# Two batches of edges divided 96 and 64 columns, and later targets scaled by VectorE

### What does this kernel compute?

```python
row, col = (edge_index[0], edge_index[1])          # dst, src
W = jnp.zeros((OUTDIM, INDIM)).at[row, col].add(nnz_weight)
return x @ W.T + bias                              # x: layernorm of the nodes
```

### What does the change do?

The batches get 96 and 64 columns (12 and 8 blocks of chunks) and 128 and 96 slots (16 and 12 slot blocks); the sums are 160 columns and 224 slots as before. From slot block 6 on, VectorE multiplies the eight targets of a block by their weights in one instruction, instead of ScalarE in eight. TensorE turns a tile ahead of the products of a block in every block, where batch one had it behind them. The rest of the diff addresses the tiles by column and slot instead of by batch.

```diff
-BJ = EJ // BATCHES
+BJ = (96, 64)
...
-WS = 112
+WS = (128, 96)
 STEP = 8
-CHUNK_BLOCKS = BJ // STEP
-SLOT_BLOCKS = WS // STEP
+CHUNK_BLOCKS = [n // STEP for n in BJ]
+SLOT_BLOCKS = [n // STEP for n in WS]
+LATE = 6
...
+        slots_at = lambda n, a: at_slot[:, n % 2, 0:STEP * WS[a]].rearrange("p (k s) -> p k s", k=STEP)
+        values_at = lambda n, a: value[:, n % 2, 0:STEP * 2 * WS[a]].rearrange("p (k v s) -> p k v s", k=STEP, v=2)
...
             def one_hots_of_slots(a, i):
...
-                after(dve, scaled, STEP * n)
-                nc.vector.tensor_tensor(target, spread(sorted_row[:, a, 0, cols], 2, SB),
-                                        spread(iota_ps[:, 0:SB], 1, STEP), ALU.is_equal).then_inc(targets, 1)
+                after(dve, scaled, STEP * min(n, LATE))
+                after(dve, scaled_late, n - LATE)
+                one_hot = nc.vector.tensor_tensor(target, spread(sorted_row[:, 0, cols], 2, SB),
+                                                  spread(iota_ps[:, 0:SB], 1, STEP), ALU.is_equal)
 
                 after(dve, products, STEP * (n - 1))
-                nc.vector.tensor_tensor(source[:, n % 2, :, :], spread(sorted_row[:, a, 1, cols], 2, RC),
+                if n < LATE:
+                    one_hot.then_inc(targets, 1)
+                else:
+                    link(one_hot)
+                    nc.vector.tensor_tensor(weighted[:, n % 2, :, :], target, spread(sorted_weight[:, cols], 2, SB),
+                                            ALU.mult).then_inc(scaled_late, 1)
+                nc.vector.tensor_tensor(source[:, n % 2, :, :], spread(sorted_row[:, 1, cols], 2, RC),
                                         spread(iota_ps[:, 0:RC], 1, STEP), ALU.is_equal).then_inc(sources, 1)
...
-            for i in range(1, SLOT_BLOCKS):
-                if i <= CHUNK_BLOCKS:
-                    weigh_chunks(1, i - 1)
-                weigh_slots(0, i)
-                take_products(0, i - 1)
-                if i == FIRST_TILE:
+            for n in range(sum(SLOT_BLOCKS)):
+                if 1 <= n <= CHUNK_BLOCKS[1]:
+                    weigh_chunks(1, n - 1)
+                if n < LATE:
+                    weigh_slots(n)
+                if n >= 1:
+                    take_products(n - 1)
+                t = n - FIRST_TILE
+                if t == 0:
                     act.wait_ge(shifts, 1)
...
+                if 0 <= t < NT:
+                    normalise(t)
+                if 1 <= t <= NT:
+                    take_turned(t - 1)
+            take_products(sum(SLOT_BLOCKS) - 1)
...
-            multiply(0, 0)
-            for i in range(1, SLOT_BLOCKS):
-                if i <= CHUNK_BLOCKS:
-                    move_chunks(1, i - 1)
-                multiply(0, i)
-                if FIRST_TILE <= i:
-                    turn(i - FIRST_TILE)
-            for i in range(SLOT_BLOCKS):
-                if i + SLOT_BLOCKS - FIRST_TILE < NT:
-                    turn(i + SLOT_BLOCKS - FIRST_TILE)
-                multiply(1, i)
+            for n in range(sum(SLOT_BLOCKS)):
+                if 1 <= n <= CHUNK_BLOCKS[1]:
+                    move_chunks(1, n - 1)
+                if 0 <= n - FIRST_TILE < NT:
+                    turn(n - FIRST_TILE)
+                multiply(n)
```

More of the change, by code:

```diff
@@ L44 @@
 CLASSES = (D // P) * (D // RC)
-WS = 112
+WS = (128, 96)
 STEP = 8
-CHUNK_BLOCKS = BJ // STEP
-SLOT_BLOCKS = WS // STEP
-assert (BJ * EP + CLASSES * (P - 1)) // P <= WS and WS % STEP == 0 and BJ % STEP == 0
+CHUNK_BLOCKS = [n // STEP for n in BJ]
+SLOT_BLOCKS = [n // STEP for n in WS]
+LATE = 6
+assert sum(BJ) == EJ and all((j * EP + CLASSES * (P - 1)) // P <= w and j % STEP == 0 and w % STEP == 0 for j, w in zip(BJ, WS))
 class Shared:
@@ L304, in prepare @@
         key = sb("key", [EP, EJ])
-        so_far = scratch[0:EP, 3 * STEP * SB:3 * STEP * SB + CLASSES * BJ]
-        member = scratch[0:EP, 3 * STEP * SB + CLASSES * BJ:3 * STEP * SB + CLASSES * BJ * 3 // 2].bitcast(F16)
+        cells = scratch[0:EP, 3 * STEP * SB:8 * STEP * SB]
+        so_far_of = [cells[:, 0:CLASSES * n] for n in BJ]
+        member_of = [cells[:, CLASSES * n:CLASSES * n * 3 // 2].bitcast(F16) for n in BJ]
         cube = lambda ap: ap.rearrange("p (c j) -> p c j", c=CLASSES)
@@ L315, in prepare @@
         owner = sb("slot_owner", [P, BATCHES])
[L316 to L321, removed]
-        at_lane = sb("at_lane", [EP, 2, STEP, P])
[L323 to L327, removed]
+        slot_class = sb("slot_class", [1, sum(WS)], I32)
+        position = sb("position", [EP, EJ])
+        position_i = sb("position_i", [EP, EJ], I32)
+        lane = sb("position_lane", [EP, EJ])
+        slot = sb("position_slot", [EP, EJ])
+        whole_i = class_i
+        at_lane = sb("at_lane", [EP, 2, STEP, P])
+        at_slot = sb("at_slot", [EP, 2, STEP * max(WS)])
+        value = sb("slot_value", [EP, 2, STEP * 2 * max(WS)])
+        sorted_i = sb("sorted_key_i", [P, 3, sum(WS)], I32)
+        sorted_row = sb("sorted_row", [P, 2, sum(WS)])
+        sorted_weight = sb("sorted_weight", [P, sum(WS)])
         target = scratch[:, 0:STEP * SB].rearrange("p (k e) -> p k e", k=STEP)
@@ L379, in prepare @@
         FIRST_TILE = NT // 2 + 2
+        scaled_late = sem("late_targets_weighted")
         OWNERS = 2 * BATCHES * CLASSES
+        first_column = [0, BJ[0]]
+        first_chunk_block = [0, CHUNK_BLOCKS[0]]
+        first_slot = [0, WS[0]]
+        first_slot_block = [0, SLOT_BLOCKS[0]]
+        slots_at = lambda n, a: at_slot[:, n % 2, 0:STEP * WS[a]].rearrange("p (k s) -> p k s", k=STEP)
+        values_at = lambda n, a: value[:, n % 2, 0:STEP * 2 * WS[a]].rearrange("p (k v s) -> p k v s", k=STEP, v=2)
         block = ctx.enter_context(nc.Block())
@@ L413, in give_keys @@
             def give_keys(a, i):
-                n = a * CHUNK_BLOCKS + i
+                n = first_chunk_block[a] + i
                 pool.wait_ge(slots, n + 1)
                 after(pool, chunks, STEP * (n - 1))
-                cols = slice(i * STEP, (i + 1) * STEP)
-                keys = key[:, a * BJ + i * STEP:a * BJ + (i + 1) * STEP]
-                nc.gpsimd.tensor_tensor(value[:, n % 2, :, 0, :], at_slot[:, n % 2, :, :], spread(keys, 2, WS),
+                nc.gpsimd.tensor_tensor(values_at(n, a)[:, :, 0, :], slots_at(n, a), spread(key[:, n * STEP:(n + 1) * STEP], 2, WS[a]),
                                         ALU.mult).then_inc(keyed, 1)
@@ L423, in add_slots @@
                 for k in range(STEP):
-                    s = i * STEP + k
-                    g = a * WS + s
-                    owner_class = pool.value_load(slot_class[0:1, a, s:s + 1], min_val=0, max_val=CLASSES - 1)
+                    g = first_slot[a] + i * STEP + k
+                    owner_class = pool.value_load(slot_class[0:1, g:g + 1], min_val=0, max_val=CLASSES - 1)
                     pool.wait_ge(taken, g // 2 + 1)
@@ L433, in _ @@
             pool.wait_ge(keys_ready, 1)
-            for i in range(CHUNK_BLOCKS):
+            for i in range(CHUNK_BLOCKS[0]):
                 give_keys(0, i)
@@ L438, in _ @@
             pool.wait_ge(classes_ready, 1)
-            for i in range(1, SLOT_BLOCKS):
-                if i <= CHUNK_BLOCKS:
+            for i in range(1, SLOT_BLOCKS[0]):
+                if i <= CHUNK_BLOCKS[1]:
                     give_keys(1, i - 1)
@@ L446, in _ @@
                     nc.gpsimd.tensor_tensor(inverse[:], variance[:], half_power[:], ALU.pow).then_inc(inverses, 1)
-            add_slots(0, SLOT_BLOCKS - 1)
+            add_slots(0, SLOT_BLOCKS[0] - 1)
             pool.wait_ge(classes_ready, 2)
-            for i in range(SLOT_BLOCKS):
+            for i in range(SLOT_BLOCKS[1]):
                 add_slots(1, i)
@@ L471, in count_rows @@
             def count_rows(a):
-                link(nc.vector.tensor_tensor(cube(member), spread(class_f[:, a * BJ:(a + 1) * BJ], 1, CLASSES),
-                                             spread(c.iota[0:EP, 0:CLASSES], 2, BJ), ALU.is_equal))
-                link(nc.vector.tensor_tensor_scan(so_far, c.ones[0:EP, 0:1].broadcast_to([EP, CLASSES * BJ]), member,
+                so_far, member = so_far_of[a], member_of[a]
+                columns = slice(first_column[a], first_column[a] + BJ[a])
+                link(nc.vector.tensor_tensor(cube(member), spread(class_f[:, columns], 1, CLASSES),
+                                             spread(c.iota[0:EP, 0:CLASSES], 2, BJ[a]), ALU.is_equal))
+                link(nc.vector.tensor_tensor_scan(so_far, c.ones[0:EP, 0:1].broadcast_to([EP, CLASSES * BJ[a]]), member,
                                                   0.0, ALU.mult, ALU.add))
-                link(nc.vector.tensor_copy(ends[:, 1:CLASSES + 1], cube(so_far)[:, :, BJ - 1]))
+                link(nc.vector.tensor_copy(ends[:, 1:CLASSES + 1], cube(so_far)[:, :, BJ[a] - 1]))
                 nc.vector.tensor_tensor(row_total[:], ends[:, 1:CLASSES + 1], ends[:, 0:CLASSES], ALU.subtract
```

(84 more changed lines are left out.)

4 lines of the change are left out of this document (removed).

### Where does the old version spend its time?

How to read it: one execution, slowest core, us unless ns; L and a number is a source line. 1 busy time by engine, 2 the same in 40 slices (tenths; PEclk the granted TensorE clock), 3 DMA queues, 4 the chain that set the end, 5 groups by cost and what they waited for, 6 DMA issues and landing times. The chain is left out here.

```text
span 1822.9 us, 25309 instructions
## 1 busy us (share of the span) xinstructions
PE 1493.4 (82%) x6811; PEld 918.9 (50%) x6861; DVE 1129.6 (62%) x2293; ACT 613.1 (34%) x1855; POOL 839.7 (46%) x1041
## 2 busy tenths in 40 slices
PE   2577766699992999999994757998999999679998
PEld 1566644344462444444443644666666666345554
DVE  8896334389961111112114857899888989379895
ACT  1367665301110000000001214666666667311110
POOL 2267667621103777672002337777777776000000
PEclk9888888899995999999997988999999999689999
DMA  8000000132215866666203212212222133200001
GB/s 322 1 1 1 1 1 1 40 116 58 67 28 184 297 220 222 213 209 218 102 23 118 72 45 61 58 58 57 54 57 58 58 53 40 110 9 12 35 23 44
DMA packets 61126, 152.41 MB, mean 84 GB/s; under 512 B 15737, under 2 KB 26992, under 8 KB 60918
## 3 DMA queue, kind: packets, MB, share of 16 engines
q1 hardware_dynamic: 28950, 91.81, 14.0%
q0 software_dynamic: 17664, 37.51, 8.9%
q10 hardware_dynamic: 14432, 22.16, 3.7%
HBM read 116.83 MB, written 34.43 MB: 83 GB/s over the span
## 5 line engine op out<-in xcount | busy, mean ns | idle before, releaser
L1124 PE MATMUL hidden_ps<-ixing_and_expert_weights,token_turned 128*128 x544 | 238.4, 596 | 0.4 <-issue 0.3
L1453 POOL DMA_INDIRECT left_of_edge<-left_rows,gather_index x200 | 192.3, 962 | 86.6 <-issue 47.2
L1082 POOL DMA_INDIRECT edge_rows<-edge_row,address x160 | 188.5, 1178 | 80.7 <-issue 67.9
L431 POOL TENSOR_TENSOR mix<-mix,ixing_and_expert_weights 128x256 f32 x224 | 162.4, 725 | 78.3 <-POOL mix L431 50.9
L692 PE MATMUL slot_product<-ixing_and_expert_weights 128*128 128x256 f32 x448 | 137.7, 455 | 73.6 <-ACT ixing_and_expert_weights L619 70.7
L1556 ACT ACTIVATE edge_value<-left_of_edge,edge_value 128x64 f32<-128x64 f32 x800 | 195.8, 336 | 0.1
L1198 DVE TENSOR_TENSOR expert_hidden<-hidden_ps,expert_bias 128x512 f32<-128x512 f32 x17 | 11.8, 691 | 260.1 <-PE hidden_ps L1124 260.1
L1124 PEld LDWEIGHTS hidden_ps<-ixing_and_expert_weights,token_turned 128*128 128x128 f32 x544 | 102.8, 192 | 124.2 <-issue 124.2
L692 PEld LDWEIGHTS slot_product<-ixing_and_expert_weights 128*128 128x128 f32 x448 | 95.2, 225 | 110.5 <-ACT ixing_and_expert_weights L611 57.8
L879 PE MATMUL node_product<-mix,ixing_and_expert_weights 128*128 128x512 f32 x320 | 143.8, 605 | 6.0 <-PEq L99 6.0
L1488 DVE TENSOR_REDUCE slot_best<-score_spread_ps 128x4 f32<-128x512 f32 x200 | 136.6, 684 | 4.7 <-PE score_spread_ps L1613 4.6
(11 more groups left out here) (320 smaller groups left out, 2701.8 us busy)
## 6 DMA issues: line engine op xcount, KB each, us to landing
ixing_and_expert_weights<-in_L_ffn_w SPq DMA_DIRECT2D x8, 4096.0 KB, 16.8
expert_weight<-in_L_ffn_w SPq DMA_DIRECT2D x8, 2048.0 KB, 9.9
token_rows<-mix SPq DMA_DIRECT2D x17, 512.0 KB, 14.0
slot_token<-token_rows ACTq DMA_DIRECT2D x17, 512.0 KB, 3.7
expert_rows<-expert_result ACTq DMA_DIRECT2D x17, 512.0 KB, 6.1
expert_bias<-in_L_ffn_b SPq DMA_DIRECT2D x16, 512.0 KB, 16.3
x_nodes<-in_x SPq DMA_DIRECT2D x9, 512.0 KB
out<-x_nodes SPq DMA_DIRECT2D x9, 512.0 KB
```

The lines of the kernel that those rows point to most:

```text
L431: nc.gpsimd.tensor_tensor(mine, mine, sums[:, g // 2 % 2, g % 2:g % 2 + 1, :], ALU.add).then_inc(added, 1)
L1082: pool.indirect_dma_start(out=edge_rows, out_offset=bass.IndirectOffsetOnAxis(ap=raw.address[:, j:j + 1], axis=0), in_=raw.row[:, j, :], i ...
L1124: ins = pe.matmul(hidden_ps[:, j, cols], token_turned[:, j, k, :], weight1[:, buffer, k, cols], start=(k == 0), stop=(k == KT - 1))
L1453: pool.indirect_dma_start(out=left[:, j, k, :], out_offset=None, in_=left_rows, in_offset=bass.IndirectOffsetOnAxis(ap=index[:, j, k:k + 1 ...
```

### How long did it take before?

| what | before |
|---|---|
| median of 3 | 1823.91 us |
| the profiled execution, its own time | 1824.89 us |
| span of the profiled execution | 1822.9 us |
| granted TensorE clock, mean | 0.924 |
| GpSimd adds into the matrix (L431), 224 | 162.4 us busy |
| ScalarE copies of products (L619), 112 | 582 ns each |
| ScalarE scaling of targets (L611), 224 | 68.4 us busy |
| TensorE transposes of tiles (L702), 80 | 13.9 us busy |
| first add, first add of slot block 16 | at 101.66 us and 262.55 us |

### What was expected?

The prediction took the slot sums, GpSimd's 224 in-order adds into the mixing matrix, to bound the kernel where the change acts. Its terms, +12 - 5 - 7 = 0, gave 1823 us, range 1815 to 1830.

### Did it help?

Change in run time: +2.7%.

The change made the kernel slower: 1873.91 us (median of 4 runs, 1870.11 to 1875.38) against 1823.88 (4 runs, one more than in the table of the kernel before), a ratio of 1.0271 with a 95% interval of 1.0253 to 1.0289.

A forecast was written before the change was run, and what follows sets the result against it.

The forecast's parts named there:

- that it has: Matrix stage: scaling leaves ScalarE from block six and costs VectorE 1.2 us, for which it has the time.
- The gaps between tile blocks: Matrix stage, GpSimd waiting for ScalarE: nine tile blocks keep about 1.5 us each; excess waits fall from 20 to 13, -7 us.
- The chain that was named: After ScalarE's last copy: normalising, half of the copy, eight transposes, a product pair and its copy, some 4.8 us against 3.4 in hand.
- the way to the slower side that the forecast gave as its strongest: TensorE's clock falls between short bursts, transposes and products double, gaps grow to some 2.3 us, 1830 us; slower overall 0.23.
- The later start: Before GpSimd's first add: twelve batch-one blocks at 256 columns instead of ten make about 45 us for 33, +12 us.
- The key products: On GpSimd's chain of adds: seven key products at about 1.45 us replace nine at 1.68, -5 us.

### Why was the prediction wrong?

The change was forecast to move nothing much, 1823 us with a range of 1815 to 1830, and it costs 50 us. Half of that, and the largest single part, comes from a place that the forecast did not look at. The other half lies in the stage that it did sum: a term that it did not have, and one that it mis-sized.

**Main cause: the loop of the attention on VectorE was moved in the instruction stream.** The forecast summed only the stage that the diff changes and took the rest of the kernel as fixed. The rest is fixed in its instructions, but not in their place. The late scaling adds 65 instructions to VectorE's stream ahead of the attention loop of 312. From then on, in five rounds, the first VectorE instruction of the round waits 4.1 to 4.5 us for issue (time in which it waits for nothing that the profile shows), 21.2 us together, the instruction queue carries 25 packets more of 8.2 KB, and the stretch of the gathers takes 477.4 us instead of 451.7. The kernel before with 65 do-nothing instructions at the end of VectorE's part of the matrix stage, where VectorE is idle, took 1848.2 us against 1823.3: +24.9 us. The changed kernel with 63 of them, which make the shift 128 instructions, took 1845.7 against 1873.9: -28.2 us. In the six kernels in which 1234 or 1362 instructions stand ahead of the loop, the gathers of the attention took 452 to 455 us, in the two with 1299 it was 477 and 481.

The Trainium skill, "Runtime: NRT & Kernel Launch", section "Instruction fetch mechanics", says that instructions are fetched ahead in order only: "A taken branch whose target isn't in the current 2-page window forces a DMA fetch of the target page before execution can continue". The traces agree in kind: the wait stands at the first instruction behind the loop's branch. The page has blocks of 16 KiB of 256 instructions, which by our estimate from these figures makes 64 bytes an instruction and 8 KB for 128 of them. The traces show packets of 8.2 KB on that queue, and a shift by 128 instructions restored the time.

**The slow adds: a term that the sum did not have.** The forecast said that the scaling costs VectorE 1.2 us a block "that it has". VectorE had the time, but 22 of GpSimd's adds did not stay as they were: an add of 0.73 us that met one of these multiplications took up to 1.76, and the busy time of the 224 adds, all of it on the path, rose from 162.4 to 179.9 us. With the weights read from PSUM instead of SBUF, and nothing else changed (both kernels with the 63 do-nothing instructions), the adds took 162.5 us for 178.9, and the kernel 15.0 us less. The forecast looked at whether an engine was busy and not at what it shares with the engine on the path.

The Trainium skill, "SBUF — State Buffer", section "Who interferes with whom", says of VectorE (DVE) that "a DVE instruction with two SBUF inputs contends with a GpSimd instruction that reads SBUF". The trace agrees: the one-hot instructions of VectorE, 2.28 us long with one input in PSUM, leave the adds at 0.72 us. The section calls the shared pair of ports an exclusive lock, so by it an add that comes second is held until the multiplication ends and then runs. The trace agrees here too: each of the 22 long adds ended 0.58 to 0.59 us behind the end of a multiplication, whenever it had started, and a multiplication that started while an add was running took up to 1.77 us instead of 1.23.

**The gaps between tile blocks: a term that was mis-sized.** The forecast had the waits beyond the normal spacing fall by 7 us, because nine gaps of about 1.5 us would remain of the wait for ScalarE. They hardly fell: the wait for ScalarE is 27.0 us for 26.9, and the nine gaps come to 21.0 us, five of them 2.6 to 3.0. The chain that was named is right: normalise, copy, transpose, first products, copy. Its size was right for a tile that met TensorE at full clock. The forecast had 4.8 us for it and 3.4 us of adds in hand. At a granted clock of 1.00 the chain took 4.6 us, eight transposes 1.07 of them, and with 4.0 us of adds in hand, one of them a slow one, the gap was 0.60 us. At a granted clock of 0.59, mostly the lower of the two levels, 1.2 GHz for 2.4, it took 5.9 us against 3.3 in hand, the eight transposes 1.94 and the first pair of products 1.6 up to its copy, and the gap was 2.64 us; TensorE had stood idle for 5.2 us before.

Five of the ten tiles had transposes of 1.94 us, where three had about 1.9 before the change. The mean clock of 190 to 280 us hardly differs, 0.84 before, 0.83 after and 0.81 with the tiles behind the products, so what differs is which work falls into the slow part and who waits for it. This is the way to the slower side that the forecast gave as its strongest, with 7 us for it, and it came true in part. With the tiles turned behind the products, again beside the changed kernel with 63 do-nothing instructions, the wait for ScalarE fell from 26.1 to 6.6 us and the kernel by 18.3 us. The late scaling by itself does help here: with ScalarE scaling all targets and the rest as changed, that wait was 32.3 us instead of 26.1 to 27.0.

**The later start: right.** Forecast +12 us, measured +11.0. With the columns divided 80 and 80, and again 63 do-nothing instructions on both sides, the first add came back to 101.2 us and the kernel was 10.8 us faster.

**The key products: right.** These are GpSimd's products with the keys of batch two, which stand between its adds. Forecast -5 us for seven of 1.45 us instead of nine of 1.68. A key product of batch two takes 1.47 us in the trace, so 10.3 us replace 15.1. It is the one gain of the division, and with the columns divided 80 and 80 the stretch of the adds was only 2.6 us longer.

The sum of what was measured, by the traces: +11.0 for the later start; +17.5 for the slow adds, -4.8 for the key products and about -0.9 for the rest of the chain, together the +11.8 between first and last add; +25.7 in the attention loop; +0.2 elsewhere. That is 48.7 us, the difference of the two spans.

Left open: whether it is the number of 8 KB packets over which a loop of 312 instructions lies that decides, or where it lies in a larger block. Places 0, 65 and 128 behind the old one were run, and these three do not tell the two apart. Of the 25.7 us in the attention 21.2 are the five waits; the rest was not traced to an instruction. The 2.4 us between the last add and the first gather were not looked into either.

### What carries over to other kernels?

Check two things that a diff does not show: what the engine that gets the work shares with the engine on the path, and whether the new instructions shift a loop further down in that engine's stream. Both are seen quickly: the longest instead of the mean duration of a line, and the "issue" waits at the first instruction of a loop with the packets of the instruction queue beside them. A few do-nothing instructions on the engine, put where it is idle, tell the second from everything else, and they should be tried before a change of such a kernel is judged: here 25 us of its 50 had nothing to do with its idea.

### What did the runs show of the hardware that was not expected?

- The place of a loop in VectorE's instruction stream is worth 25 us: 312 instructions of loop body cost 4.1 to 4.5 us in each of five rounds at 65 instructions behind their old place, and at most 0.3 us at the old place or 128 behind it.
- A multiplication of 128 x 1024 fp32 on VectorE slows a GpSimd add of 128 x 256 from 0.73 to up to 1.76 us when both of its inputs lie in SBUF, and not when one lies in PSUM; the delay goes both ways, as the multiplication took 1385 ns on average (1414 in the changed kernel with 63 filler instructions) instead of 1221. The two take turns: all 22 long adds end 0.58 to 0.59 us behind a multiplication.
- Eight transposes of a tile took 1.94 us at a granted clock of 0.59, with 5.2 us of idle TensorE before them, and 1.07 us at 1.00, with 3.1 us of idle before them, in the same trace.
- Taking 2.4 us of work per block off ScalarE while giving its next block a longer chain left the wait for it where it was, 26.9 and 27.0 us.
